# A decoder layer on one core: score maxima added in PSUM by TensorE, C rows copied by ScalarE, seven GpSimd steps instead of eight

## The chip, the cores and the metric

One core of a Trainium2 chip runs the whole kernel. The metric is the device time of one execution in microseconds; the median of the runs is compared. The engines are TensorE (PE in the profile), VectorE (DVE), ScalarE (ACT), GpSimd (POOL) and SyncE (SP, which issues every DMA of this kernel).

## The reference, cut to what matters

Three blocks, each followed by `layernorm(x + block)`, on x of 128 sequences x 64 positions x 128 channels:

```python
# 1. selective state space block, 256 inner channels, 16 states
h  = silu(conv4(x @ W_in_raw) + conv_b);  ts, Bmat, C = split(h @ W_x)
dt = softplus(ts @ W_dt + b_dt)
state[t] = exp(dt * A) * state[t-1] + dt * Bmat * h      # per channel and state
y[t] = sum over states of state[t] * C[t];  out = ((y + h * D) * silu(gate)) @ W_out
# 2. cross attention on ctx, 16 heads of 8
score = q @ k.T / sqrt(8), masked;  p = softmax(score);  out = (p @ v) @ Wo.T + bo
# 3. tanh((x @ weight @ aux1 @ aux2) + bias)
```

The softmax subtracts each row's maximum before the exponential. All of it is float32.

## The kernel before, in words

The 128 sequences go in G = 16 groups of 8, so that one tile has 512 columns (8 sequences x 64 positions). The program is a software pipeline over iterations k = -2 to 18; in iteration k a group is in each of the stages "B" (conv input), "A" (step sizes, B and C rows), "S" (the scans, group k), "T" (output projection and attention of group k-1) and "U", "V" (the rest of group k-2 and k-3). Every engine runs its own list of instructions strictly in order and waits on semaphores; nothing is scheduled at run time.

A group's scans are STEPS = 16 steps (n = 0 to 15). A step takes 4 states of 64 channels: partitions hold (state, channel) pairs, and a step has two tiles of 512 columns, 1024 together. Steps 2p and 2p+1 form pair p; pairs 0 to 3 are the first half of the channels, 4 to 7 the second, and pair p uses the four states of quarter q = p mod 4. In each step:

- ACT (`exp_da`, L744) writes exp(dt A) into PSUM banks 0 and 1 (two instructions). A tile's bank is used again in each step, so exp of step n waits for scan n-1 of that tile.
- POOL (`dbu_of`, L1269) multiplies u_rep by b_rep. It goes up to three steps ahead (three buffers).
- DVE (`scan`, L1064) runs the recurrence, two instructions.
- The states are multiplied by the C rows, 1024 columns, `times_c`: for pairs 0, 2, 4, 6 (eight steps) on POOL (L1279) from `c_rep` in SBUF; for pairs 1, 3, 5, 7 on DVE (L1071) from PSUM bank 2 (C_BANK), which PE fills once a pair with a selection matmul (`selc`, L668).
- PE adds the products over states into the y bank (`add_y`, L544).

Between these stand the other stages' pieces, at fixed step numbers. PE's are in the table PIECES, one list for each n. The parts that the steps below use:

- SP, in this order in an iteration: b_rep of quarters 2 and 3, c_rep of quarter 2, x_in, 16 key blocks (k_bd), dt_rep and u_rep of the second half of group k, x_res, bc_rows (L349 to L381); then it waits for o (ACT's third normalisation, m = 10) and stores it (L384), stores dt and u (L409, L411), loads dt_rep, b_rep quarter 0 and u_rep of the first half of group k+1 (L414 to L419), stores u again, loads b_rep quarter 1 and c_rep quarter 0 (L423, L424) and ctx_in (L427). The b_rep loads at the top of the next iteration wait until POOL has done its dbu of step 15 (L354). `c_rep` has two places, for quarters 0 and 2. All loads go through one queue.
- ACT, at m = 6 to 10: exp 6, qT; exp 7, second normalisation of group k-2 (`x`, L756, which waits for POOL's small rstd instructions of step 6), two softplus of dt with a table load before and after; exp 8, v copies, exp of the probabilities of pair of sequences 0; exp 9, copies of their transposes; exp 10, copies of ctxT and attT, third normalisation (`o`).
- Scores: in slots n = 6, 9, 12, 15 PE writes the scores of a pair of sequences into banks 5 and 6. DVE takes the negated row maxima (`pair_max`, L1033) and adds them into SBUF (`subtract_max`, L1040) at n = 7, 10, 13, 0; ACT's `exp_probs` (L764) works in place in SBUF at m = 8, 11, 14, 1; PE transposes the result (L514) one slot later.

Of the kernel before, what the change touches and what calls it, by code (L numbers as in the profile page):

```python
# [6 lines left out]
def decoder_layer(nc, t, out_dram):  # L7
# [37 lines left out]
    POOL_PAIRS = (0, 2, 4, 6)  # L45

    C_PLACES = sorted({pair % NQ for pair in POOL_PAIRS})

    def by_pool(n):
        return n // 2 in POOL_PAIRS  # L50

    def products(n, pool):
# [4 lines left out]
    DVE_STEPS = STEPS - POOL_STEPS  # L57

# [12 lines left out]

    PIECES = [
# [25 lines left out]
    JOBS = [piece for slot in PIECES for piece in slot if piece[0][-1] != "-"]  # L98

# [14 lines left out]
    def bank_of(name, k):  # L114
        return next(j[1] for j in jobs(k) if j[0] == name)

# [29 lines left out]
    with ctx:  # L146
# [8 lines left out]
        selc = sb("selc", [SSP, NQ, P])  # L155
# [39 lines left out]
        c_rep = sb("c_rep", [P, len(C_PLACES), R])  # L195
# [42 lines left out]
        c_loaded = [sem(f"c{i}_loaded") for i in C_PLACES]  # L238
# [10 lines left out]
        c_ready = sem("c_ready")  # L249
# [6 lines left out]
        exp_ready = sem("exp_ready")  # L256
        f_ready = sem("f_ready")
# [30 lines left out]
        def _(sp):  # L288
# [47 lines left out]
            def load_c(place, group):  # L336

                q = C_PLACES[place]
                last = max(pair for pair in POOL_PAIRS if pair % NQ == q)
                if group > 0:  # L340
                    sp.wait_ge(cs_pool, (group - 1) * POOL_STEPS + products(2 * last + 2, True))
                spread_states(c_rep[:, place, :], NS + N4 * q, group, c_loaded[place])
# [6 lines left out]
            for k in range(-2, G + 3):  # L349
                kk = kinds(k)  # L350
                nxt = (k + 1) % 2
                if "S" in kk:

                    wait(sp, dbu_ready, k * STEPS)  # L354
                    for q in (2, 3):
                        spread_states(b_rep[:, q, :], N4 * q, k, b_loaded[q])
                    load_c(1, k)
# [12 lines left out]
                if "S" in kk:  # L370
# [14 lines left out]
                if k == -1:  # L385
# [14 lines left out]
                    load_c(0, 0)  # L400
                    sp.wait_ge(bank_read[bank_of("dt1", k)], read("dt1", k))
# [3 lines left out]
                elif "A" in kk:  # L405
# [18 lines left out]
                    load_c(0, k + 1)  # L424
                if "S" in kk and k + 1 < G:
# [9 lines left out]
        def _(pe):  # L435
# [21 lines left out]
            def iteration(k, par):  # L457
# [31 lines left out]
                def scores(j):  # L489


                    i = j // 2
                    job(f"sc{j}")
                    wait(pe, bank_read[bank_of(f"sc{j}", k) + 1], read_before(f"sc{j}", bank_of(f"sc{j}", k) + 1, k))
                    first = bank_of(f"sc{j}", k)
                    banks = [ps[:, first, :], ps[:, first + 1, :]]
                    if j == 0:
# [5 lines left out]
                    for b in range(2):  # L503
                        for c in range(2):
                            half = slice(c * HP * HD, (c + 1) * HP * HD)
                            last = mm(banks[c][b * S:(b + 1) * S, :], qT[half, (2 * i + b) * S:(2 * i + b + 1) * S],  # L506
                                      k_bd[half, 2 * i + b, :, :], start=False, stop=True, skip_group_check=True)
                    last.then_inc(work_ready, 1)

                def transpose_probs(j):  # L510
                    bank = job(f"pt{j}")
                    pe.wait_ge(pr_ready, (k - (2 if j >= 6 else 1)) * NP + j // 2 + 1)
# [36 lines left out]
                def piece(name):  # L549
# [74 lines left out]
                    if kind == "sc":  # L624
                        scores(c)
# [22 lines left out]
                def products_of(pair, group):  # L648

                    end = 2 * pair + 2  # L650
                    if by_pool(2 * pair):
                        pe.wait_ge(cs_pool, group * POOL_STEPS + products(end, True))
                    else:
                        pe.wait_ge(cs_ready, group * DVE_STEPS + products(end, False))

# [34 lines left out]
        def _(act):  # L690
# [27 lines left out]
            def iteration(k, par):  # L718
# [27 lines left out]

                def normalise(w, group, src, dst, done):
# [12 lines left out]
                def exp_probs(i):  # L760

                    scored = k - 1 if i == 3 else k
                    act.wait_ge(bank_read[bank_of(f"sc{2 * i}", scored)], read(f"sc{2 * i}", scored))
                    A(pr[:, i % 2, :, :], pr[:, i % 2, :, :], ACT.Exp).then_inc(pr_ready, 1)  # L764
# [159 lines left out]
        def _(dve):  # L924
# [40 lines left out]
            const(V.memset(selc[:, :, :], 0.0))  # L965
# [5 lines left out]
            for e in range(2):  # L971
                const(V.memset(v_bd[e * S:(e + 1) * S, :, :, e * VW + HD:e * VW + HD + 1], 1.0))
            const(V.tensor_copy(selc[DTR:SSP, :, :].rearrange("p q (i c) -> p (q i) c", c=C32),
                                ident[DTR:SSP, DTR + NS:SSP].unsqueeze(2).to_broadcast([2 * NS, NS, C32])))
# [20 lines left out]
            def iteration(k, par):  # L995
# [35 lines left out]
                def pair_max(i, it):  # L1031
                    _, src = scores(i, it)
# [34 lines left out]
                def times_c(n):  # L1067
                    dve.wait_ge(scanned, (k * STEPS + n + 1) * 2)
                    dve.wait_ge(c_ready, k * (DVE_STEPS // 2) + products(n, False) // 2 + 1)
# [90 lines left out]
                def second_t(n):  # L1160
# [4 lines left out]
                    if n in (7, 10, 13):  # L1165
# [187 lines left out]
```

## Time and profile before

| what | value |
|---|---|
| median of 3 runs | 1138.17 us (1132.63 to 1138.94) |
| the profiled execution | 1136.27 us; its span, first to last instruction, 1134.5 us |
| busy, share of the span | DVE 1029.4 us (91%), POOL 1020.4 (90%), PE 901.7 (79%), ACT 736.0 (65%) |
| mean granted TensorE clock | 0.938 of full speed |
| DMA queue of SP | 121842 packets, 132.97 MB, 50.6% of the 16 engines' span |

The profile is one execution. Busy times are those of an engine's own instructions; what ended an engine's idle time is inferred from semaphores. A row of a timeline gives the start and the length of one instruction, or of several of a kind in a row (xN), in us from the start of the span, and in brackets how long the engine was idle before it and what released it. Rows of PE give modelled ends.

### The profile page before, as it was taken

What the parts mean: (1) busy time and instruction counts of PE and PEld (TensorE: products, weight loads), DVE (VectorE), ACT (ScalarE), POOL (GpSimd) and SP (SyncE); (2) the same over time, 40 slices, a digit from 0 to 9 for tenths busy, and PEclk for the clock granted to TensorE, in tenths of its full rate; (3) what the DMA queues carried; (4) which work ended last, traced back from release to release, by engine and by line L of the source; (5) the groups of instructions that cost most, each with busy time, mean ns of one, the idle gap of its engine ahead of it and who ended that gap; (6) DMA issues with size and microseconds to landing.
All of it is one profiled execution on the core that took longest, in us unless ns stands there. A gap on an engine that the chain in (4) does not pass through costs nothing. (4 is left out here: it accounts for less than half of the span.)

```text
span 1134.5 us, 18716 instructions
## 1 busy us (share of the span) xinstructions
PE 901.7 (79%) x6412; PEld 431.8 (38%) x6412; DVE 1029.4 (91%) x1466; ACT 736.0 (65%) x1211; POOL 1020.4 (90%) x584
## 2 busy tenths in 40 slices
PE   5767797888878788887978888787888878786883
PEld 2212243344434334443434344343433434333352
DVE  4688999999999999999999999999999999999951
ACT  3354757658685766867676776867577585856562
POOL 3799999999999999999999999999999999999712
PEclk9768999998999999999999999999999999979896
DMA  4944654744637484553638457253746537274000
GB/s 122 223 114 110 139 124 107 169 94 113 146 82 156 87 194 97 142 134 85 149 73 199 92 145 147 80 139 72 200 92 177 114 87 159 70 159 88 11 19 19
DMA packets 121936, 134.17 MB, mean 118 GB/s; under 512 B 33553, under 2 KB 67826, under 8 KB 121842
## 3 DMA queue, kind: packets, MB, share of 16 engines
q1 hardware_dynamic: 121842, 132.97, 50.6%
q8 instruction: 52, 0.85, 0.3%
q14 instruction: 42, 0.34, 0.1%
HBM read 106.70 MB, written 22.02 MB: 113 GB/s over the span
## 5 line engine op out<-in xcount | busy, mean ns | idle before, releaser
L1064 DVE TENSOR_TENSOR_SCAN st<-ps,dbu 128x512 f32<-128x512 f32 x512 | 594.2, 1205 | 30.1 <-POOL dbu L1269 10.2
L1269 POOL TENSOR_TENSOR dbu<-u_rep,b_rep 128x1024 f32<-128x1024 f32 x256 | 600.3, 2364 | 9.6 <-DMA u_rep<-u_rows 9.6
L744 ACT ACTIVATE ps<-dt_rep,a_rep 128x504 f32<-128x504 f32 x512 | 344.7, 683 | 190.2 <-DVE st L1064 185.8
L1279 POOL TENSOR_TENSOR st<-st,c_rep 128x1024 f32<-128x1024 f32 x128 | 302.6, 2364 | 27.6 <-DVE st L1064 27.6
L544 PE MATMUL ps<-st,ysel 128*32 128x512 f32 x1024 | 158.0, 695 | 78.8 <-DVE st L1071 51.0
L1071 DVE TENSOR_TENSOR st<-st,ps 128x1024 f32<-128x1024 f32 x128 | 155.5, 1215 | 1.9
L565 PE MATMUL ps<-xTp,w_conv 128*128 128x512 f32 x256 | 128.8, 628 | 21.0 <-DVE att L1051 18.0
L764 ACT ACTIVATE pr<-pr 128x1024 f32<-128x1024 f32 x64 | 67.5, 1055 | 74.5 <-DVE pr L1040 74.1
L514 PE MATMUL ps<-ident,pr 128*128 128x128 f32 x512 | 70.5, 282 | 46.6 <-ACT pr L764 45.9
L514 PEld LDWEIGHTS ps<-ident,pr 128*128 128x128 f32 x512 | 57.4, 144 | 88.9 <-issue 86.9
L527 PEld LDWEIGHTS ps<-v_bd,prT 128*64 128x64 f32 x2048 | 65.7, 139 | 52.2 <-issue 39.8
L1033 DVE TENSOR_REDUCE nmax<-ps 128x16 f32<-128x1024 f32 x64 | 77.1, 1205 | 3.4 <-PE ps L506 3.4
L1040 DVE TENSOR_TENSOR pr<-ps,nmax 128x1024 f32<-128x1024 f32 x64 | 78.1, 1220 | 1.7
L565 PEld LDWEIGHTS ps<-xTp,w_conv 128*128 128x128 f32 x256 | 47.0, 197 | 80.5 <-issue 45.4
L527 PE MATMUL ps<-v_bd,prT 128*64 128x18 f32 x2048 | 72.1, 213 | 2.7 <-ACT prT L733 2.7
L588 PE MATMUL ps<-ssp,w_dt 97*128 97x512 f32 x64 | 38.6, 690 | 43.5 <-ACT x L756 41.1
L544 PEld LDWEIGHTS ps<-st,ysel 128*32 128x32 f32 x1024 | 21.3, 113 | 134.0 <-DVE st L1071 62.6
L733 ACT ACTIVATE prT<-ps 128x512 f32<-128x512 f32 x128 | 68.9, 587 | 5.3 <-PE ps L514 4.9
L506 PE MATMUL ps<-k_bd,qT 64*64 64x512 f32 x512 | 71.0, 625 | 0.0
L756 ACT ACTIVATE x<-ps,rstd 128x128 f32<-128x128 f32 x128 | 48.1, 456 | 33.7 <-POOL rstd L1242 33.7
L668 PE MATMUL ps<-ssp,selc 96*128 96x512 f32 x128 | 66.6, 601 | 0.0
L1285 POOL TENSOR_TENSOR u<-dt,h 128x512 f32<-128x512 f32 x32 | 40.7, 1273 | 17.7 <-ACT dt L789 17.7
(125 smaller groups left out, 1133.1 us busy)
## 6 DMA issues: line engine op xcount, KB each, us to landing
dt_rep<-dt_rows SPq DMA_DIRECT2D x124, 256.0 KB, 4.8
u_rep<-u_rows SPq DMA_DIRECT2D x124, 256.0 KB, 7.3
b_rep<-bc_rows SPq DMA_DIRECT2D x256, 64.0 KB, 4.8
dt_rows<-dt SPq DMA_DIRECT2D x32, 256.0 KB, 2.5
u_rows<-u SPq DMA_DIRECT2D x32, 256.0 KB, 3.2
c_rep<-bc_rows SPq DMA_DIRECT2D x128, 64.0 KB, 4.2
x_in<-in_x_dram SPq DMA_DIRECT2D x16, 256.0 KB, 3.1
ctx_in<-in_ctx_dram SPq DMA_DIRECT2D x16, 256.0 KB, 6.6
```

Of the source, the lines that this page charges most:

```text
L506: last = mm(banks[c][b * S:(b + 1) * S, :], qT[half, (2 * i + b) * S:(2 * i + b + 1) * S], k_bd[half, 2 * i + b, :, :], start=False, stop= ...
L514: last = nc.tensor.transpose(bank[:, c * P:(c + 1) * P], pr[:, j // 2 % 2, j % 2, c * P:(c + 1) * P], ident[:, :])
L527: last = mm(bank[b * S:(b + 1) * S, c * 2 * VW:(c + 1) * 2 * VW], src[:, (c % 4) * P + b * S:(c % 4) * P + (b + 1) * S], v_bd[:, 2 * i + b ...
L544: last = mm(ps[j * C32:(j + 1) * C32, Y_BANK, :], ysel[:, :], st[:, states(group, n), c * R:(c + 1) * R], start=False, stop=q == NQ - 1, s ...
L565: mm(ps[:, bank_of(name, k), :], w_conv[:, tap, c * P:(c + 1) * P], xTp[:, par if c == 0 else nxt, :, tap:tap + S], start=tap == 0, stop=F ...
L744: A(batches(da[:, c, :])[:, :, 1:], batches(dt_rep[:, first + c, :])[:, :, 1:], ACT.Exp, scale=a_rep[:, first + c, q:q + 1]).then_inc(exp_ ...
L1033: V.tensor_reduce(nmax[:, i % 2, :], src, AX.X, ALU.max, negate=True).then_inc(max_ready, 1)
L1040: V.tensor_tensor(pr[:, i % 2, :, :].rearrange("p c (h s) -> p (c h) s", s=S), src, nmax[:, i % 2, :].unsqueeze(2).to_broadcast([P, H, S]) ...
L1064: V.tensor_tensor_scan(st[:, states(k, n), c * R:(c + 1) * R], da[:, c, :], dbu[:, (k * STEPS + n) % NDB, c * R:(c + 1) * R], 0.0, ALU.mul ...
L1071: V.tensor_tensor(both, both, ps[:, C_BANK, :].unsqueeze(1).to_broadcast([P, 2, R]), ALU.mult).then_inc(cs_ready, 1)
L1269: Q.tensor_tensor(dbu[:, (group * STEPS + n) % NDB, :].rearrange("p (c r) -> p c r", c=2), u_rep[:, first:first + 2, :], b_rep[:, q, :].un ...
L1279: Q.tensor_tensor(both, both, c_rep[:, place, :].unsqueeze(1).to_broadcast([P, 2, R]), ALU.mult).then_inc(cs_pool, 1)
```

## The change

1. **Maxima.** For pairs of sequences 0, 1 and 2 (PE_SUBS) of every group but the last one's (which is in the tail), DVE only takes the negated maxima. PE adds them to the scores in banks 5 and 6 with two matmuls of the identity on the maxima, broadcast (`less_maxima`, three pieces "sc0", "sc2", "sc4" in slots 7, 10, 13), and ACT's `exp_probs` reads PSUM and writes SBUF. Pair 3 stays as it was.
2. **C rows.** The selection matmul and its constant are gone. `c_rep` has four places, all four quarters are loaded, and ACT copies a quarter from SBUF into C_BANK (`copy_c`) right after exp of step m = 2, 6, 10, 12, 14. Quarter 1 is loaded by SP behind quarter 0, quarter 3 behind the second half's u_rep.
3. **Shares.** POOL does the products of steps 0, 1, 4, 5, 8, 9, 12; step 13 goes to DVE, which now has nine.

```diff
-    POOL_PAIRS = (0, 2, 4, 6)
+    POOL_C = (0, 1, 4, 5, 8, 9, 12)
     def by_pool(n):
-        return n // 2 in POOL_PAIRS
+        return n in POOL_C
+    C_PAIRS = [p for p in range(STEPS // 2) if not (by_pool(2 * p) and by_pool(2 * p + 1))]
...
-        [("sc0", 5, "T"), ("dt1", 7, "A")],
-        [("v", 4, "T")],
+        [("sc0-", 5, "T"), ("dt1", 7, "A")],
+        [("v", 4, "T"), ("sc0", 5, "T")],
...
-        [("ctr", 4, "S"), ("sc2", 5, "T")],
-        [("pv0", 4, "T"), ("ffn", 7, "U")],
+        [("ctr", 4, "S"), ("sc2-", 5, "T")],
+        [("pv0", 4, "T"), ("ffn", 7, "U"), ("sc2", 5, "T")],
...
-        [("xtr", 7, "B"), ("kT", 4, "S"), ("sc4", 5, "T")],
-        [("pv1", 4, "T"), ("conv0-", 7, "B")],
+        [("xtr", 7, "B"), ("kT", 4, "S"), ("sc4-", 5, "T")],
+        [("pv1", 4, "T"), ("sc4", 5, "T"), ("conv0-", 7, "B")],
...
+            def load_c(q, group):
                 if group > 0:
+                    wait(sp, cs_pool, (group - 1) * POOL_STEPS + products(2 * (q + NQ) + 2, True))
+                    wait(sp, c_ready, (group - 1) * len(C_PAIRS) + sum(p <= q + NQ for p in C_PAIRS))
+                spread_states(c_rep[:, q, :], NS + N4 * q, group, c_loaded[q])
...
-                    load_c(1, k)
+                    load_c(2, k)
...
                     spread_channels(u_rep, u_rows, k, 1, u_loaded[1])
+                    load_c(3, k)
...
                     spread_states(b_rep[:, 1, :], N4, k + 1, b_loaded[1])
                     load_c(0, k + 1)
+                    load_c(1, k + 1)
...
+                def less_maxima(i):
+                    first = bank_of(f"sc{2 * i}", k)
+                    pe.wait_ge(max_ready, (k - 1) * NP + i + 1)
+                    for c in range(2):
+                        last = mm(ps[:, first + c, :], ident[:, :],
+                                  nmax[:, i % 2, c * HP:(c + 1) * HP].unsqueeze(2).to_broadcast([P, HP, S]),
+                                  start=False, stop=True, skip_group_check=True)
                     last.then_inc(work_ready, 1)
...
-                    if "S" in kk and n % 2 == 0 and not by_pool(n):
-                        wait(pe, cs_ready, k * DVE_STEPS + products(n, False))
-                        mm(ps[:, C_BANK, :], selc[:, step_of(n)[1], :], ssp[0:SSP, par, :], start=True,
-                           stop=True).then_inc(c_ready, 1)
...
-                        if "S" in kk and n == 2 * pair + (3 if by_pool(2 * pair) else 2):
+                        if "S" in kk and n == 2 * pair + (3 if by_pool(2 * pair + 1) else 2):
...
+                def copy_c(pair):
+                    act.wait_ge(c_loaded[pair % NQ], (k + 1) * N4 * 16)
+                    wait(act, cs_ready, k * DVE_STEPS + products(2 * pair, False))
+                    A(ps[:, C_BANK, :], c_rep[:, pair % NQ, :], ACT.Copy).then_inc(c_ready, 1)
...
+                    if on_pe(i, made):
+                        act.wait_ge(work_ready, ready(name, made))
+                        A(pr[:, i % 2, :, :], ps[:, bank:bank + 2, :], ACT.Exp).then_inc(bank_read[bank], 1)
+                    else:
+                        act.wait_ge(bank_read[bank], read(name, made))
+                        A(pr[:, i % 2, :, :], pr[:, i % 2, :, :], ACT.Exp).then_inc(pr_ready, 1)
...
                     if "S" in kk:
                         exp_da(m)
+                    if "S" in kk and m % 2 == 0 and m // 2 in C_PAIRS:
+                        copy_c(m // 2)
...
-                    if n in (7, 10, 13):
+                    if n in (7, 10, 13) and not on_pe((n - 7) // 3, k):
                         subtract_max((n - 7) // 3, k)
```

## Rows read from the trace of the kernel before

**Rows 1.** One stretch, groups 1 to 14: length, then each engine's busy us (count), clock, DMA.
```profile
124.00:1037.00 913.00, 751.64 (x5553) 362.73 (x5553) 880.87 (x1233) 629.38 (x1030) 879.76 (x486) 0.96 0.55 126
```

**Rows 2.** Timeline of ACT, steps 7 to 10 of one group, then 6 and 7 of the next.
```profile
843.65 1.51 ACT L756 ACTIVATE x<-ps,rstd 128x128 f32<-128x128 f32 x4 [1.13 <-POOL rstd L1242]
...
851.38 1.06 ACT L764 ACTIVATE pr<-pr 128x1024 f32<-128x1024 f32 x1
...
856.99 1.64 ACT L756 ACTIVATE o<-f,rstd 128x128 f32<-128x128 f32 x4
...
903.04 0.69 ACT L744 ACTIVATE ps<-dt_rep,a_rep 128x504 f32<-128x504 f32 x1 [0.29 <-DVE st L1064]
904.01 0.69 ACT L733 ACTIVATE qT<-ps,bq 128x512 f32<-128x512 f32 x1 [0.28 <-PE ps L623]
...
908.81 1.51 ACT L756 ACTIVATE x<-ps,rstd 128x128 f32<-128x128 f32 x4 [1.06 <-POOL rstd L1242]
```

**Rows 3.** Timeline of POOL, from step 13 of one group to step 8 of the next.
```profile
874.31 2.36 POOL L1279 TENSOR_TENSOR st<-st,c_rep 128x1024 f32<-128x1024 f32 x1
876.63 6.99 POOL L1269 TENSOR_TENSOR dbu<-u_rep,b_rep 128x1024 f32<-128x1024 f32 x3
...
899.30 2.35 POOL L1279 TENSOR_TENSOR st<-st,c_rep 128x1024 f32<-128x1024 f32 x1
...
917.22 2.36 POOL L1279 TENSOR_TENSOR st<-st,c_rep 128x1024 f32<-128x1024 f32 x1 [1.55 <-DVE st L1064]
```

**Rows 4.** u_rep of a first half: its four issues, and time from issue to landing.
```profile
L333 SPq DMA_DIRECT2D u_rep<-u_rows x4: 422/432/439, 865.2 to 866.7; - x4
...
DMA to landing us min/median/max: 5.5/6.7/8.1
```

**Rows 5.** Timeline of SP's DMA issues, the same stretch.
```profile
869.54 3.06 SPq L325 DMA_DIRECT2D c_rep<-bc_rows  x4
872.64 0.43 SPq L427 DMA_DIRECT2D ctx_in<-in_ctx_dram  x1
874.37 3.55 SPq L325 DMA_DIRECT2D b_rep<-bc_rows  x8
877.97 1.81 SPq L325 DMA_DIRECT2D c_rep<-bc_rows  x4
```

**Rows 6.** u_rep of a second half: its four issues, and time from issue to landing.
```profile
L333 SPq DMA_DIRECT2D u_rep<-u_rows x4: 302/426/432, 894.2 to 895.5; - x4
...
DMA to landing us min/median/max: 6.3/7.5/9.0
```

**Rows 7.** Groups by line: shapes, count, busy us, mean ns, idle before and releaser.
```profile
L1279 POOL TENSOR_TENSOR st<-st,c_rep 128x1024 f32<-128x1024 f32 x128 | 302.6, 2364 | 27.6 <-DVE st L1064 27.6
L1071 DVE TENSOR_TENSOR st<-st,ps 128x1024 f32<-128x1024 f32 x128 | 155.5, 1215 | 1.9
L1040 DVE TENSOR_TENSOR pr<-ps,nmax 128x1024 f32<-128x1024 f32 x64 | 78.1, 1220 | 1.7
L668 PE MATMUL ps<-ssp,selc 96*128 96x512 f32 x128 | 66.6, 601 | 0.0
L733 ACT ACTIVATE ctxT<-ps 128x512 f32<-128x512 f32 x16 | 9.2, 578 | 0.0
L744 ACT ACTIVATE ps<-dt_rep,a_rep 128x504 f32<-128x504 f32 x512 | 344.7, 683 | 190.2 <-DVE st L1064 185.8
```

**Rows 8.** Timeline of DVE, step 4 of the same group.
```profile
896.68 2.33 DVE L1064 TENSOR_TENSOR_SCAN st<-ps,dbu 128x512 f32<-128x512 f32 x2
```

**Rows 9.** Timeline of PE, slots 7 and 13 of one group.
```profile
848.34 1.62 PE L600 MATMUL ps<-wT,ctxT 128*64 128x64 f32 x32
...
869.95 1.98 PE L565 MATMUL ps<-xTp,w_conv 128*128 128x512 f32 x4
```

**Rows 10.** x_res, the load issued right behind it: time from issue to landing.
```profile
L378 SPq DMA_DIRECT2D x_res<-in_x_dram x1: 432/432/432, 896.0 to 896.0; - x1
...
DMA to landing us min/median/max: 9.0/9.0/9.0
```

More of the change, by code:

```diff
@@ L98, in decoder_layer @@
     JOBS = [piece for slot in PIECES for piece in slot if piece[0][-1] != "-"]
+    PE_SUBS = (0, 1, 2,)
     def states(k, n):
@@ L115, in bank_of, with on_pe, pairs @@
         return next(j[1] for j in jobs(k) if j[0] == name)
+    def on_pe(i, k):
+        return k < G and i in PE_SUBS
+    def pairs(i, k, pe):
+        return sum(on_pe(j % NP, j // NP + 1) == pe for j in range((k - 1) * NP + i + 1))
     def ready(name, k):
@@ L194, in decoder_layer @@
         b_rep = sb("b_rep", [P, NQ, R])
-        c_rep = sb("c_rep", [P, len(C_PLACES), R])
+        c_rep = sb("c_rep", [P, NQ, R])
         dbu = sb("dbu", [P, NDB, 2 * R])
@@ L237, in decoder_layer @@
         b_loaded = [sem(f"b{q}_loaded") for q in range(NQ)]
-        c_loaded = [sem(f"c{i}_loaded") for i in C_PLACES]
+        c_loaded = [sem(f"c{i}_loaded") for i in range(NQ)]
         dt_loaded = [sem(f"dt_half{i}_loaded") for i in range(NH2)]
@@ L256, in decoder_layer @@
         exp_ready = sem("exp_ready")
+        c_ready = sem("c_ready")
         f_ready = sem("f_ready")
@@ L487, in rows_of, with scores @@
                        skip_group_check=True)
[L489 to L495, printed above, removed]
+                def scores(i):
+                    name = f"sc{2 * i}"
+                    job(name)
+                    first = bank_of(name, k)
+                    wait(pe, bank_read[first + 1], read_before(name, first + 1, k))
                     banks = [ps[:, first, :], ps[:, first + 1, :]]
-                    if j == 0:
+                    if i == 0:
                         wait_read("qT")
@@ L507, in scores @@
                                       k_bd[half, 2 * i + b, :, :], start=False, stop=True, skip_group_check=True)
+                    last.then_inc(scored if on_pe(i, k) else work_ready, 1)
+                def less_maxima(i):
[5 more added lines that the diff above has]
+                                  start=False, stop=True, skip_group_check=True)
                     last.then_inc(work_ready, 1)
@@ L511, in transpose_probs @@
                     bank = job(f"pt{j}")
-                    pe.wait_ge(pr_ready, (k - (2 if j >= 6 else 1)) * NP + j // 2 + 1)
+                    made = k - 1 if j >= 6 else k
+                    if on_pe(j // 2, made):
+                        wait_read(f"sc{j // 2 * 2}")
+                    else:
+                        pe.wait_ge(pr_ready, pairs(j // 2, made, False))
                     for c in range(HP // 2):
@@ L623, in piece @@
                         mm(bank, wT[:, 0, :], x1T[:, :], start=True, stop=True).then_inc(work_ready, 1)
-                    if kind == "sc":
-                        scores(c)
+                    if kind == "sc" and (first or not on_pe(c // 2, k)):
+                        scores(c // 2)
+                    elif kind == "sc":
+                        less_maxima(c // 2)
                     if kind == "pt":
@@ L648, in products_of @@
                 def products_of(pair, group):
[L650 to L654, printed above, removed]
+                    for by in {by_pool(2 * pair), by_pool(2 * pair + 1)}:
+                        if by:
+                            pe.wait_ge(cs_pool, group * POOL_STEPS + products(2 * pair + 2, True))
+                        else:
+                            pe.wait_ge(cs_ready, group * DVE_STEPS + products(2 * pair + 2, False))
                 if k >= G:
@@ L1031, in pair_max @@
                 def pair_max(i, it):
-                    _, src = scores(i, it)
+                    made = it - 1 if i == 3 else it
+                    if on_pe(i, made):
+                        bank = bank_of(f"sc{2 * i}", made)
+                        src = ps[:, bank:bank + 2, :].rearrange("p c (h s) -> p (c h) s", s=S)
+                        dve.wait_ge(scored, pairs(i, made, True))
+                    else:
+                        _, src = scores(i, it)
+                    if i >= 2 and on_pe(i - 2, made):
+                        dve.wait_ge(work_ready, ready(f"sc{2 * i - 4}", made))
+                    if i < 2 and made > 1 and on_pe(i + 2, made - 1):
+                        dve.wait_ge(work_ready, ready(f"sc{2 * i + 4}", made - 1))
                     V.tensor_reduce(nmax[:, i % 2, :], src, AX.X, ALU.max, negate=True).then_inc(max_ready, 1)
```

29 lines of the change are left out of this document (9 added, 20 removed).

## The prediction, made before the changed kernel had run

> **What bounds the kernel now.** First the busy time of the long middle stretch, which holds fourteen groups: VectorE is busy 880.87 and GpSimd 879.76 of 913 us [rows 1], 96% each, so 913 / 14 = 65.2 us a group with 62.9 of work on either. That looks as if work taken from both were simply gained. The timelines say what else goes round in the same 65 us; they are read in the order GpSimd, ScalarE, SyncE. The time from one second normalisation on ScalarE to the next, 843.65 to 908.81, is one period, 65.16 us [rows 2]. Three loops close in it.
>
> Loop A, engines alone: GpSimd runs without a gap from the product of step 8 until it has made rstd in step 6, then ScalarE normalises, makes dt and exp 8, VectorE scans step 8, and GpSimd, which has waited 1.55 us for that scan, begins again at 917.22 [rows 3].
>
> Loop B, through DRAM: ScalarE runs without a gap from the normalisation to the end of o at 856.99 + 1.64 = 858.63 [rows 2]; then SyncE stores dt and u and loads them spread out; u_rep's last part, issued at 866.65, lands 8.1 us later, at 874.78 [rows 4]; GpSimd's first dbu of the next group begins at 876.63 [rows 3], 1.85 us after that, and its steps 0 to 6 lead to the next normalisation.
>
> Loop C, SyncE's own list: behind the same o it ends with ctx_in at 872.64 + 0.43 = 873.07, waits for GpSimd until 874.37, a slack of only 1.30 us [rows 5], and then issues without a stop up to the second half's u_rep, last issue 895.54, landing 9.0 later at 904.5 [rows 6]. Nothing of the kernel before needs that early: ScalarE's exp 6 ends at 903.73 [rows 2] and needs nothing of it.
>
> **The change part by part**, by durations of [rows 7].
>
> Subtractions: 3 a group leave VectorE, 3 x 1.220 = 3.66 us; one product comes, 1.215. Net -2.44 a group. On GpSimd one product goes, -2.36. If all of it were gained: some 2.4 a group.
>
> In loop A only part is. Between scan 8 and scan 4 of the next group VectorE has next to no idle time, and it loses there only two subtractions for one product: -1.22. Scan 4 ends at 896.68 + 2.33 = 899.01 [rows 8] and GpSimd's product of step 4 follows at 899.30 [rows 3]; GpSimd could come 2.36 earlier, the scan only 1.22. With a slack of some 0.2 us between them loop A shortens by about 1.4, to 63.8.
>
> PE: the selection matmuls go, 128 instructions by 66.6 / 128 = 0.52 us, two to a product; 15 groups x 3 pairs x 2 banks x 2 = 180 of the same kind come, 94 us for 67. PE is busy 751.64 of 913 [rows 1], so the sum is covered; the place is not. The two new matmuls of a pair are four instructions, as the four convolution matmuls of 1.98 us [rows 9]. In slot 7 they come behind the v matmuls, which end at 849.96 [rows 9], so they end near 851.94, while ScalarE comes to the exponential at 851.38 [rows 2]: it waits 0.55 us (0.65 by four selection matmuls of 0.52), and exp 9, exp 10 and o are queued behind it. VectorE's maximum itself is done well before. Pairs 1 and 2 have a like wait at steps 11 and 14, off loops B and C; if one delays a scan, loop A gets it (some 0.6 us). The exponential has the same 1024 columns, at the same price.
>
> C copies: 5 a group on ScalarE. Between the nearest copy from PSUM, 0.578, and an exp from SBUF into PSUM, 0.683; I take 0.58, being a plain copy. ScalarE has room for 2.9 us (629.38 of 913 busy [rows 1]), except in two places. The copy of step 10 stands before o, where there was no gap: +0.55, as neighbours on ScalarE overlap a little. The copy of step 6 needs quarter 3, which is next.
>
> SyncE: 8 more loads of 64 KB a group. Four for quarter 1 stand between c_rep of quarter 0 and ctx_in: 1.85 us as other c_rep issues (1.81; once 3.06 with a stop [rows 5]). Their wait for copy_c of step 10 is over by then. The 1.30 us of slack are used up, so everything behind moves. Four for quarter 3 stand behind the second half's u_rep. x_res stands there now: issued at 896.02, it lands at 905.0 [rows 10], 0.5 after u_rep. u_rep's own four parts, 256 KB each, land from 900.6 to 904.5 [rows 6], 1.3 apart. So quarter 3, 256 KB in all, lands 0.5 to 1.3 behind u_rep; I take 1.2, near the rate of u_rep's kind of packets: 905.7. ScalarE asks for it at 903.73. **This is the new wait**: in copy_c of step 6, with qT, exp 7 and the second normalisation queued behind it.
>
> The Trainium skill ("DMA: Bandwidth & Descriptors", Anatomy of one DMA) fits a transfer, issued another way than here, as about 2.0 us plus its bytes over 436 GB/s. By that page quarter 3 would land by about 900 and the copy would never wait; the sum would then be that of rival 1 below. Against it stands x_res in the same place, 9.0 us for 256 KB [rows 10].
>
> Sum of loop C with the change: normalisation to end of o 14.98 + 0.55 + 0.55; to the end of ctx_in 14.44 + 1.85; from the first b_rep to u_rep's last issue 21.17; to landing 9.0 + 1.2; then, 0.1 for the signal, the copy 0.58, qT 0.6 and both exp 7 at 1.25 before the next normalisation. That is 16.08 + 16.29 + 21.17 + 10.2 + 2.5 = 66.3 us, against 65.16: +1.1. Loop B becomes 65.16 - 1.85 + 1.1 = 64.4, loop A 63.8; both are shorter than C, so their gains are idle time.
>
> From group 3 on o is stored, and loop C closes from there: 12 periods x 1.1 = +13. In groups 1 and 2 quarter 3 is late too without being behind o, an estimate of +3 for both from the same landing. The last group has one product less on GpSimd, -2.4, and no loop behind it. The start constants, two short instructions of VectorE: nothing, they hide behind the first loads, and without that cover they are no longer than one product, 1.2. Together +14 on the profiled execution's 1136.3, so 1150; the median of the runs shown is 1.9 higher, so 1152.
>
> **The rivals.** (1) Quarter 3 comes in time, or ScalarE's gaps in steps 6 and 7 take up its wait: then loops A and B set the period. For it: from exp 6 to the next normalisation there are 908.81 - 903.73 = 5.08 us, the three pieces and the signal want 2.5, so some 2.5 can be spared [rows 2], and at the old times quarter 3 would land 2.0 after exp 6, just inside. Against it: the 1.85 us of issues and 1.1 of ScalarE, less the slack of 1.30 [rows 5], move it to 3.65. Loop B at 64.4 gives 13 x 0.75 = 10 us and 2 at the end: 1126; with loop A alone, 13 x 1.4 = 18 and 2 give 1118. Faster; the point that decides is whether quarter 3 lands less than those 2.5 us after exp 6. A short landing, as the Trainium skill's fit above has it, would be this case. (2) The two cancel: loop C at 65.2, for instance with quarter 3 landing with x_res and issues without stops, leaves 1138. (3) The queue itself chokes: if the stop of 1.2 us seen in one c_rep issue [rows 5] comes in each group, loop C is 67.5 and the time 1152 + 12 x 1.2 = 1166. (4) TensorE as the bound: the new matmuls hold up add_y and so the scans; PE has 160 us to spare in the stretch [rows 1], so I give it nothing.
>
> **How the numbers follow.** A measurement of this kernel tells 0.5% (5.7 us) from no change. Loop C as summed 0.48, at 1144 to 1162; (3) 0.08; (2) 0.17; (1) 0.27. Slower 0.56, same 0.17, faster 0.27. The likeliest is 1152. The range leaves out the ends of (1) and (3): 1118 to 1168.
>
> **What would show it.** Right: ScalarE idle ahead of the step 6 copy with a c_rep load as releaser, some 2 to 4 us in most groups; SyncE no longer waiting for GpSimd at the first b_rep; GpSimd and VectorE busy about 38 and 35 us less, yet with more idle time; rstd ready before ScalarE asks. Wrong: that copy without a wait, and GpSimd's waits for u_rep or for scans in its place.

## The result, and the profile after

The changed kernel takes 1144.54 us (median of 11 runs, 1140.52 to 1150.08) against 1136.91 for the kernel before (11 runs, 1132.63 to 1138.94). The ratio is 1.0071, 95% interval 1.005 to 1.0093: a little slower, by some 8 us. The profiled execution took 1143.78 us, of which its span is 1141.7; the span before was 1134.5, so the two traces have 7.2 us to explain. (Of one experiment below, the one without maxima on TensorE, two of four runs took 1204 and 1206 us at a lower granted clock, 0.87 against 0.90, and are left out.)

The page of the changed kernel, part 1 and the first line of part 4:

```profile
PE 933.5 (82%) x6464; PEld 435.4 (38%) x6464; DVE 997.5 (87%) x1435; ACT 766.4 (67%) x1291; POOL 983.5 (86%) x568
...
POOL 31%; PE 15%; issue 15%; SPq 11%; DMA 11%; ACT 9%; DVE 8%; DVEq 0%; POOLq 0%; ACTq 0%
```

The work moved as the change says: over the whole span VectorE is busy 31.9 us less than before, GpSimd 36.9 less, TensorE 31.8 more and ScalarE 30.4 more. In the long middle stretch both engines that were at 96% [rows 1] are at 92% now; columns are again length, the busy time of PE, PEld (TensorE's weight loads), DVE, ACT and POOL, clock, DMA share, GB/s:

```profile
124.00:1037.00 913.00, 788.74 (x5588) 369.05 (x5588) 843.63 (x1181) 651.82 (x1093) 835.60 (x466) 0.94 0.55 131
```

VectorE and GpSimd work less, and the kernel is not faster: they wait. The groups by line (of the whole span) and the waits of the same stretch (us in total, times, longest) say for what. First ScalarE's copies and GpSimd's and VectorE's products:

```profile
L775 ACT ACTIVATE ps<-c_rep 128x512 f32<-128x512 f32 x80 | 47.5, 594 | 84.6 <-DMA c_rep<-bc_rows 55.8 <-DVE st L1116 28.8
L1322 POOL TENSOR_TENSOR st<-st,c_rep 128x1024 f32<-128x1024 f32 x112 | 264.5, 2361 | 57.5 <-DVE st L1109 57.3
L1116 DVE TENSOR_TENSOR st<-st,ps 128x1024 f32<-128x1024 f32 x144 | 174.9, 1215 | 19.4 <-ACT ps L775 18.0
```

```profile
ACT ps L775 <- DMA c_rep<-bc_rows: 45.2, 13, 5.3
...
POOL st L1322 <- DVE st L1109: 56.1, 27, 5.0
```

The first wait is new: 13 times, 3.5 us each on average, ScalarE stands ahead of the copy of step 6 because the C rows of quarter 3 are not there; these are groups 2 to 14, every one of them. The products of GpSimd [rows 7] wait twice as long as before (57.5 against 27.6) for scans that are late after it. One such place, on ScalarE's timeline from one second normalisation to the next:

```profile
852.37 1.49 ACT L786 ACTIVATE x<-ps,rstd 128x128 f32<-128x128 f32 x4
...
866.44 1.64 ACT L786 ACTIVATE o<-f,rstd 128x128 f32<-128x128 f32 x4
...
911.01 0.69 ACT L768 ACTIVATE ps<-dt_rep,a_rep 128x504 f32<-128x504 f32 x1 [0.29 <-DVE st L1109]
917.02 0.60 ACT L775 ACTIVATE ps<-c_rep 128x512 f32<-128x512 f32 x1 [5.33 <-DMA c_rep<-bc_rows]
917.56 0.67 ACT L757 ACTIVATE qT<-ps,bq 128x512 f32<-128x512 f32 x1
918.13 1.28 ACT L768 ACTIVATE ps<-dt_rep,a_rep 128x504 f32<-128x504 f32 x2
919.34 1.49 ACT L786 ACTIVATE x<-ps,rstd 128x128 f32<-128x128 f32 x4
```

Where before exp 6, qT and the normalisation followed with 0.3 and 1.1 us between them [rows 2], there are now 5.33 us of nothing; qT, exp 7 and the normalisation stand behind the copy, and the period here is 919.34 - 852.37 = 66.97 us. SyncE's list in the same stretch:

```profile
868.10 0.40 SPq L395 DMA_DIRECT2D out_dram<-o  x1
...
882.69 0.42 SPq L440 DMA_DIRECT2D ctx_in<-in_ctx_dram  x1
883.32 4.76 SPq L336 DMA_DIRECT2D b_rep<-bc_rows  x8
...
905.99 1.86 SPq L344 DMA_DIRECT2D u_rep<-u_rows  x4
907.94 1.76 SPq L336 DMA_DIRECT2D c_rep<-bc_rows  x4
```

It begins 0.02 us after o ends (866.44 + 1.64 = 868.08), no longer waits for GpSimd ahead of b_rep [rows 5], and issues quarter 3 behind u_rep. The landings of the two loads:

```profile
L344 SPq DMA_DIRECT2D u_rep<-u_rows x4: 432/432/432, 906.0 to 907.4; - x4
...
DMA to landing us min/median/max: 6.1/7.2/8.6
```

```profile
L336 SPq DMA_DIRECT2D c_rep<-bc_rows x4: 373/418/422, 907.9 to 909.3; - x4
...
DMA to landing us min/median/max: 7.1/7.3/7.7
```

u_rep's last part lands at 907.4 + 8.6 = 916.0 and quarter 3 at 909.3 + 7.7 = 917.0, as the copy starts. Loop C is closed.

### The profile page after: what moved, and what is told of

Same layout as the page of the kernel before. It is cut to its first block, busy times and chain, and to the rows that moved or that the text cites. A ratio compares the mean times of both kernels' runs of the same rounds, so it can differ in the third digit from the quotient of the medians.

```text
span 1141.7 us, 19200 instructions
## 1 busy us (share of the span) xinstructions
PE 933.5 (82%) x6464; PEld 435.4 (38%) x6464; DVE 997.5 (87%) x1435; ACT 766.4 (67%) x1291; POOL 983.5 (86%) x568
## 4 chain that ended last, share of the span: by engine, by line
POOL 31%; PE 15%; issue 15%; SPq 11%; DMA 11%; ACT 9%; DVE 8%; DVEq 0%; POOLq 0%; ACTq 0%
POOL dbu L1314 18%; POOL st L1322 8%; DMA c_rep<-bc_rows 6%; DVE st L1109 4%; DMA u_rep<-u_rows 4%; SPq L356 4%; SPq L344 4%; SPq L336 3%; PE ps L592 3%; ACT ps L768 2%; PE ps L528 2%; POOL rstd L1281 2%; POOL u L1328 2%; DVE nmax L1078 1%; PE ps L571 1%
## 5 line engine op out<-in xcount | busy, mean ns | idle before, releaser
L1109 DVE TENSOR_TENSOR_SCAN st<-ps,dbu 128x512 f32<-128x512 f32 x512 | 594.6, 1206 | 43.6 <-issue 21.6
L768 ACT ACTIVATE ps<-dt_rep,a_rep 128x504 f32<-128x504 f32 x512 | 340.2, 682 | 87.6 <-DVE st L1109 84.3
L1322 POOL TENSOR_TENSOR st<-st,c_rep 128x1024 f32<-128x1024 f32 x112 | 264.5, 2361 | 57.5 <-DVE st L1109 57.3
L571 PE MATMUL ps<-st,ysel 128*32 128x512 f32 x1024 | 147.7, 652 | 57.2 <-DVE st L1116 36.3
L1116 DVE TENSOR_TENSOR st<-st,ps 128x1024 f32<-128x1024 f32 x144 | 174.9, 1215 | 19.4 <-ACT ps L775 18.0
L592 PE MATMUL ps<-xTp,w_conv 128*128 128x512 f32 x256 | 126.0, 617 | 11.8 <-DVE att L1096 8.8
L775 ACT ACTIVATE ps<-c_rep 128x512 f32<-128x512 f32 x80 | 47.5, 594 | 84.6 <-DMA c_rep<-bc_rows 55.8
L528 PE MATMUL ps<-nmax,ident 128*128 128x512 f32 x180 | 89.4, 619 | 15.3 <-DVE nmax L1078 15.3
L514 PE MATMUL ps<-maskneg,identb 128*128 128x512 bf16 x128 | 41.7, 410 | 64.7 <-ACT qT L757 58.4
L757 ACT ACTIVATE prT<-ps 128x512 f32<-128x512 f32 x128 | 68.9, 589 | 19.0 <-PE ps L541 18.9
L519 PE MATMUL ps<-k_bd,qT 64*64 64x512 f32 x512 | 80.5, 702 | 0.0
L796 ACT ACTIVATE pr<-ps 128x1024 f32<-128x1024 f32 x45 | 46.1, 1024 | 19.2 <-PE ps L528 19.0
```

Of the source, the lines that this page charges most:

```text
L528: last = mm(ps[:, first + c, :], ident[:, :], nmax[:, i % 2, c * HP:(c + 1) * HP].unsqueeze(2).to_broadcast([P, HP, S]), start=False, stop ...
L571: last = mm(ps[j * C32:(j + 1) * C32, Y_BANK, :], ysel[:, :], st[:, states(group, n), c * R:(c + 1) * R], start=False, stop=q == NQ - 1, s ...
L592: mm(ps[:, bank_of(name, k), :], w_conv[:, tap, c * P:(c + 1) * P], xTp[:, par if c == 0 else nxt, :, tap:tap + S], start=tap == 0, stop=F ...
L768: A(batches(da[:, c, :])[:, :, 1:], batches(dt_rep[:, first + c, :])[:, :, 1:], ACT.Exp, scale=a_rep[:, first + c, q:q + 1]).then_inc(exp_ ...
L1109: V.tensor_tensor_scan(st[:, states(k, n), c * R:(c + 1) * R], da[:, c, :], dbu[:, (k * STEPS + n) % NDB, c * R:(c + 1) * R], 0.0, ALU.mul ...
L1116: V.tensor_tensor(both, both, ps[:, C_BANK, :].unsqueeze(1).to_broadcast([P, 2, R]), ALU.mult).then_inc(cs_ready, 1)
```

## The experiments

Theory: loop C alone sets the time, through one new reader of a late load (the copy of step 6); the loads cost nothing in themselves. Rivals: the loads and SyncE's issues cost by themselves; ScalarE's copies and TensorE's added matmuls cost by their places; or engine work still bounds. The period in the table is the mean over ten groups, from the start of the fifth exp 8 to that of the fifteenth, in one profiled execution of each kernel. The ratios are to runs of the kernel before made beside each set (medians 1136.4 to 1138.9).

```
kernel                    median us (range)          ratio to before [95%]     period
before                    1136.91                    -                         65.4
after                     1144.54 (1140.5-1150.1)    1.0071 [1.005, 1.0093]    66.6
c3_early                  1125.51 (1125.2-1127.6)    0.9898 [0.9877, 0.992]    64.9
c_by_pe                   1144.42 (1143.1-1149.8)    1.0074 [1.0052, 1.0097]   66.5
pool8                     1142.38 (1141.2-1147.4)    1.0059 [1.0039, 1.0079]   66.3
spare_loads               1136.73 (1133.6-1139.6)    0.9996 [0.998, 1.0013]    65.6
o_late                    1130.03 (1124.2-1132.5)    0.9928 [0.9902, 0.9954]   65.3
o_late_c3_early           1122.66 (1119.5-1124.6)    0.9867 [0.9828, 0.9905]   64.8
o_late_before             1138.63 (1133.9-1142.8)    1.0013 [0.9989, 1.0036]   65.6
c3_early_no_max           1173.72, 1174.96           -                         68.3
subs12                    1143.95 (1143.0-1146.7)    1.005  [1.0031, 1.0069]   66.4
subs12_o_late_c3_early    1124.88 (1124.0-1126.5)    0.9875 [0.985, 0.9899]    64.7
```

**Quarter 3 loaded earlier.** The four loads go ahead of the second half's dt_rep and u_rep; nothing else differs from the changed kernel.

```diff
                 if "S" in kk:
+                    load_c(3, k)
                     wait(sp, exp_ready, k * STEPS * 2)
...
                     spread_channels(u_rep, u_rows, k, 1, u_loaded[1])
-                    load_c(3, k)
```

> The changed kernel with one thing moved: SyncE's four loads of C quarter 3 stand ahead of the second half's dt_rep instead of behind its u_rep. Theory (the late quarter 3 closes a loop through SyncE of 66.5 us a group): the quarter lands about 13 us earlier, ScalarE no longer waits at the copy of step 6, and the loop through u_rep of the first half (about 64.5 us a group) or the engines' own loop (63.8) sets the period: 1112 to 1130 us. Rival (the new instructions themselves, copies on ScalarE and matmuls on TensorE, cost the time): 1140 to 1148, as the changed kernel.

It came out as the theory has it: 1125.51, 19 us less than the changed kernel and 1.0% less than the kernel before. The copy no longer waits for a load, on ScalarE's timeline:

```profile
898.71 1.28 ACT L768 ACTIVATE ps<-dt_rep,a_rep 128x504 f32<-128x504 f32 x2
899.93 0.58 ACT L775 ACTIVATE ps<-c_rep 128x512 f32<-128x512 f32 x1
900.65 0.69 ACT L757 ACTIVATE qT<-ps,bq 128x512 f32<-128x512 f32 x1
```

And GpSimd now has another wait, of the same stretch:

```profile
POOL dbu L1314 <- DMA u_rep<-u_rows: 26.1, 19, 4.0
POOL st L1322 <- DVE st L1109: 25.7, 24, 2.7
```

Twelve of the 19 waits, 17.8 us, stand at step 0, for the first half's u_rep: that is loop B. The others stand at step 8, for the second half's, which is now issued behind the four loads. The four loads themselves, in their new place, behind the key blocks instead of behind dt_rep and u_rep:

```profile
L336 SPq DMA_DIRECT2D c_rep<-bc_rows x4: 381/421/421, 889.6 to 891.0; - x4
...
DMA to landing us min/median/max: 2.0/2.2/2.3
```

The same 64 KB take 2.0 to 2.3 us here and 7.1 to 7.7 behind u_rep: the place in the queue is the whole price.

**Loads without a reader.** The kernel before, with eight more loads of 64 KB in each group at the two places where the change puts quarters 1 and 3, into a buffer that nobody reads.

```diff
                     spread_channels(u_rep, u_rows, k, 1, u_loaded[1])
+                    load_spare(1, k)
...
                     load_c(0, k + 1)
+                    load_spare(0, k + 1)
```

> The kernel before with only the eight added loads of 64 KB a group, in the places where the changed kernel has them, into a buffer that nobody reads. Theory: the issues and the traffic cost nothing by themselves, since nothing waits for them and SyncE's list has no other late reader: 1133 to 1141 us, as the kernel before. Rival (the added issues or the traffic delay u_rep and key loads): 1143 or more.

0.9996: nothing. The same bytes and SyncE issues that stand in the changed kernel are free here, where no engine asks for them and SyncE has slack [rows 5]. That excludes the traffic as the cost. That they don't choke the changed kernel's list either, as rival 3 of the prediction has it, is shown by the legs of its period: they sum to 66.4 us, not to 67.5 (next section).

**Selection matmuls back on TensorE.** The changed kernel, but C rows come into their bank by the old matmul; no copies, no loads of quarters 1 and 3. The maxima stay on TensorE and the shares of the products as changed.

```diff
+                    if "S" in kk and n % 2 == 0 and n // 2 in C_PAIRS:
+                        wait(pe, cs_ready, k * DVE_STEPS + products(n, False))
+                        mm(ps[:, C_BANK, :], selc[:, step_of(n)[1], :], ssp[0:SSP, par, :], start=True,
+                           stop=True).then_inc(c_ready, 1)
...
-                    if "S" in kk and m % 2 == 0 and m // 2 in C_PAIRS:
-                        copy_c(m // 2)
```

> The changed kernel with its second part undone: TensorE fills the C bank by the selection matmul again, ScalarE's copies and the loads of quarters 1 and 3 are gone; the maxima stay in PSUM and step 13 stays on VectorE. Theory: no late load, no extra issues, no copy ahead of o, so the loops stand at 63.8 to 64: 1112 to 1128 us. Rival (the maxima's wait on TensorE and ScalarE, which is kept here, is the cost): 1138 or more. Second rival (TensorE, now with 180 more matmul instructions than the kernel before, becomes the bound): 1145 or more with TensorE over 90% busy.

A miss: 1144.42, as slow as the changed kernel and in the first rival's range, though loop C has no late load in it any more. Its page, part 1, the chain, and two groups by line:

```profile
PE 981.2 (86%) x6624; PEld 465.1 (41%) x6624; DVE 997.6 (87%) x1437; ACT 728.5 (64%) x1211; POOL 985.2 (86%) x568
...
PE 36%; POOL 27%; DVE 14%; ACT 9%; issue 9%; DMA 3%; SPq 1%; DVEq 0%; POOLq 0%; ACTq 0%
...
L797 ACT ACTIVATE pr<-ps 128x1024 f32<-128x1024 f32 x45 | 46.1, 1025 | 63.3 <-PE ps L525 63.2
...
L1080 DVE TENSOR_REDUCE nmax<-ps 128x16 f32<-128x1024 f32 x64 | 77.4, 1209 | 10.2 <-PE ps L516 10.2
```

TensorE is on 36% of the chain against 15%. The exponential of the probabilities waits 63.3 / 45 = 1.4 us for the maxima's matmul; in the changed kernel it waits 0.43:

```profile
L796 ACT ACTIVATE pr<-ps 128x1024 f32<-128x1024 f32 x45 | 46.1, 1024 | 19.2 <-PE ps L528 19.0
```

How it reaches the scans is on VectorE's timeline, steps 13 and 14 of one group:

```profile
880.41 1.23 DVE L1080 TENSOR_REDUCE nmax<-ps 128x16 f32<-128x1024 f32 x1 [0.73 <-PE ps L516]
...
886.36 1.22 DVE L1118 TENSOR_TENSOR st<-st,ps 128x1024 f32<-128x1024 f32 x1 [0.87 <-PE ps L693]
```

The scores come 0.73 late, the maxima with them, the maxima's matmul behind those, and the convolution and the selection queued behind that matmul 0.87 late. Both waits stand in each of groups 3 to 13; together they are the 1.6 us by which the period is longer than with quarter 3 early (66.5 against 64.9), where neither occurs. So two of the change's parts hang together: the copies on ScalarE make the room on TensorE in which the maxima's matmuls cost far less.

**The eighth product back to GpSimd.**

```diff
-    POOL_C = (0, 1, 4, 5, 8, 9, 12)
+    POOL_C = (0, 1, 4, 5, 8, 9, 12, 13)
```

> The changed kernel with its third part undone: step 13's product goes back to GpSimd, which then has eight, and ScalarE copies four quarters instead of five. Theory: GpSimd is not on the loop that sets the period, so its 2.36 us more a group fall into its idle time but for what u_rep's wait leaves: 1140 to 1152 us. Rival (GpSimd is still the bound): 2.36 x 15 = 35 us more, about 1180. Other rival (VectorE is the bound): 1.2 x 15 = 18 less, about 1126.

1142.38, 2 us below the changed kernel and inside its range, with the copy waiting as before (44.9 us, 14 times). Giving GpSimd 2.36 us a group more costs nothing, and taking 1.2 from VectorE and one copy from ScalarE in the same move gains nothing: none of the three is the bound.

**o stored later.** This cuts loop C at its other end: SyncE's wait for o goes behind the loads for the next group, so that these don't start from o.

```diff
-                if "V" in kk and k < G:
-                    sp.wait_ge(o_ready, k - 2)
-                    sp.dma_start(out_rows[k - 3], o[:, :, :]).then_inc(stored, 16)
...
                     load_c(1, k + 1)
+                if "V" in kk and k < G:
+                    sp.wait_ge(o_ready, k - 2)
+                    sp.dma_start(out_rows[k - 3], o[:, :, :]).then_inc(stored, 16)
```

> The changed kernel with one move on SyncE's list: the store of o, and with it the wait for ScalarE's third normalisation, stands behind the loads of C quarters 0 and 1 instead of ahead of the stores of dt and u. Quarter 3 stays behind the second half's u_rep. Theory (loop through SyncE): with o off the front of the list SyncE comes to the first b_rep early again and waits there for GpSimd's dbu of step 15; from that to the landing of quarter 3 it is 31.9 us, to the next normalisation 2.6 and from there to dbu of step 15 some 30.7, in all 65.2 a group, so the time falls by about 1.3 a group to 1124 to 1137 us, and ScalarE still waits for the quarter at the copy of step 6. Rival (SyncE's order does not matter, the copy's own place does): 1141 to 1148, as the changed kernel.

> The kernel before with o's store moved in the same way and nothing else. Theory: there the engines' own loop (65.2) sets the period and the loop through u_rep had 1.5 us to spare, so nothing is gained: 1132 to 1140 us. Rival (the list of SyncE already bound the kernel before): 1128 or less.

On the changed kernel it takes 14 us off (1130.03), on the kernel before nothing (1138.63, 1.0013). So the wait for o is in the loop that bounds the changed kernel, and in none that bounded the kernel before. On the changed kernel the copy still waits, less (31.8 us, 15 times), because SyncE now stands at b_rep for GpSimd instead (8 b_rep from 872.50, after ctx_in at 868.43):

```profile
ACT ps L775 <- DMA c_rep<-bc_rows: 31.8, 15, 3.7
```

```profile
868.43 0.51 SPq L440 DMA_DIRECT2D ctx_in<-in_ctx_dram  x1
872.50 4.50 SPq L336 DMA_DIRECT2D b_rep<-bc_rows  x8
```

**Both moves.** Neither loop B nor loop C is left in the way; what remains should be loop A.

> Both moves: quarter 3 ahead of the second half's dt_rep, and o's store behind the C loads. Theory: both loops through SyncE are gone, GpSimd no longer waits for u_rep of the first half, and the engines' own loop is left at 63.8 us a group, against 64.6 with the early quarter alone: 1108 to 1120 us. Rival (u_rep's wait only covers a wait for VectorE that is just as long): 1122 to 1128, as with the early quarter alone.

1122.66, the lowest median of all, 1.3% below the kernel before. It is not at the theory's 1108 to 1120 but at the rival's 1122 to 1128. Cutting loop B as well took only 0.1 off the period (64.9 to 64.8, and the two intervals overlap), so GpSimd's wait for u_rep covered a loop of nearly the same length, as the rival says. Loop A was forecast at 63.8. Its waits on GpSimd and VectorE, from 400 to 990 us (nine groups):

```profile
POOL st L1322 <- DVE st L1109: 28.3, 30, 2.0
```

```profile
DVE yg L1123 <- ACT pr L796: 10.3, 9, 1.6
...
DVE stats L1047 <- PE ps L493: 5.1, 7, 0.7
```

GpSimd waits for no load now, only for scans. VectorE has two waits inside the loop: 1.14 us a group between steps 8 and 9, put down to ScalarE's exponential of the first pair's probabilities, and 0.57 in step 6, for the statistics' input from TensorE. ScalarE's side of the first kind:

```profile
843.70 1.02 ACT L796 ACTIVATE pr<-ps 128x1024 f32<-128x1024 f32 x1 [0.63 <-PE ps L528]
844.62 1.29 ACT L768 ACTIVATE ps<-dt_rep,a_rep 128x504 f32<-128x504 f32 x2
```

The exponential waits 0.63 us for the maxima's matmul (L528), and exp 9, for which scan 9 waits, stands behind it. The ends of the scans, taken from the timelines relative to step 8 and averaged over groups 5 to 13, against those of the kernel before: step 9 comes 0.68 later, step 5 then 0.71 earlier, step 6 again 0.33 later, and step 8 of the next group 0.63 earlier. The saved subtractions are there; the two waits take most of them back.

**First pair's maxima back on VectorE**, on both kernels, to see if that wait is what loop A lost.

```diff
-        [("sc0-", 5, "T"), ("dt1", 7, "A")],
-        [("v", 4, "T"), ("sc0", 5, "T")],
+        [("sc0", 5, "T"), ("dt1", 7, "A")],
+        [("v", 4, "T")],
...
-    PE_SUBS = (0, 1, 2,)
+    PE_SUBS = (1, 2)
```

> The changed kernel with the maximum of the first pair of sequences subtracted by VectorE again (step 7), those of pairs 1 and 2 still by TensorE; quarter 3 and o's store where the changed kernel has them. Theory: the first pair's matmuls stood on the loop through SyncE, as ScalarE waited 0.5 us for them ahead of exp 9 and o, while VectorE's subtraction at step 7 falls into a wait for exp 8; without them that loop is 0.5 us shorter in ten groups: 1136 to 1142 us. Rival (VectorE's 1.2 us more count): 1148 or more.

> The same with quarter 3 early and o's store late, so that only the engines' own loop is left; that came out at 64.7 us a group with three pairs on TensorE where 63.8 was reckoned. Theory: the difference is the first pair's wait at step 8, which delays exp 9 and with it scan 9; without it 63.9 to 64.2, so 1110 to 1118 us. Rival (something else fills the loop): 1120 to 1126, as with three pairs. Second rival (VectorE's 1.2 us more count): 1130 or more.

Both theories miss: the kernels stay where they were (1143.95 against 1144.54, 1124.88 against 1122.66, the latter in the first rival's 1120 to 1126). On the changed kernel there was little to take away: in groups 3 to 14 the first pair's exponential waits for TensorE in two, 0.63 us each, and not in the other ten. On the fast kernel the ends of the scans, taken in the same way, show why: at step 9 it gains 0.32 us and at step 6 1.02, but step 8 of the next group comes only 0.08 earlier, since the subtraction of 1.2 us is back between step 6 and step 8. The wait is real and worth about the subtraction that it replaces. For pair 0 it makes no difference who does it.

**No maxima on TensorE**, on the kernel with quarter 3 early: all subtractions are VectorE's again, with nine products.

```diff
-    PE_SUBS = (0, 1, 2,)
+    PE_SUBS = ()
...
-        [("sc0-", 5, "T"), ("dt1", 7, "A")],
-        [("v", 4, "T"), ("sc0", 5, "T")],
+        [("sc0", 5, "T"), ("dt1", 7, "A")],
+        [("v", 4, "T")],
```

(and likewise for pairs 1 and 2)

> The changed kernel with quarter 3 early and its first part undone: VectorE subtracts the maxima again, TensorE has no matmuls for them. What is left is the C rows by ScalarE and step 13 on VectorE. Theory: VectorE now has 1.2 us a group more than in the kernel before and sits on the engines' own loop, which grows to some 66 us: 1138 to 1155 us. Rival (what the maxima save on VectorE is given back in the wait for TensorE): 1122 to 1132, as with the maxima.

1173.72 and 1174.96: the direction is as expected, the size is missed by 19 us. The middle stretch of this kernel, then of the one with the maxima on TensorE:

```profile
124.00:1037.00 913.00, 715.78 (x5267) 344.37 (x5268) 862.68 (x1185) 646.88 (x1064) 817.04 (x453) 0.92 0.53 128
```

```profile
124.00:1037.00 913.00, 794.72 (x5657) 374.19 (x5657) 858.60 (x1212) 662.61 (x1110) 854.76 (x477) 0.95 0.57 134
```

VectorE's busy time in 913 us is nearly the same, 863 and 859: it has 3 x 1.22 = 3.66 us more to do in a group, and the period is 68.3 against 64.9, 3.4 longer. But the added work is not all of the 3.4. VectorE waits 1.3 us in each of 13 groups ahead of the first normalisation's statistics, for TensorE's output projection. The kernel before has this wait once, and the one with the maxima on TensorE never. The waits in this kernel, then in the kernel before:

```profile
DVE stats L1047 <- PE ps L639: 17.0, 13, 1.3
```

```profile
DVE stats L1013 <- PE ps L612: 1.3, 1, 1.3
```

Ahead of the projection stand four matmuls of the convolution. On TensorE's timeline, one group of this kernel, then of the one with the maxima on TensorE:

```profile
573.48 3.68 PE L592 MATMUL ps<-xTp,w_conv 128*128 128x512 f32 x4 [2.25 <-DVE att L1096]
```

```profile
551.98 1.99 PE L592 MATMUL ps<-xTp,w_conv 128*128 128x512 f32 x4 [0.67 <-DVE att L1096]
```

Without the maxima's matmuls TensorE has stood idle for 2.25 us there, and the four run at a granted clock of 0.54, close to the lower of the two levels (1.2 of 2.4 GHz); with them it has stood 0.67 us, and they run at 1.00. In each of groups 2 to 14 the clock there is 0.53 to 0.57 in this kernel and 1.00 in the other. By the ends of the scans, of the 3.4 us some 2.1 arise by step 14, from the subtractions, and 1.4 at step 2, behind this wait. The forecast of 66 us had no such wait, and over 13 groups 1.4 us make 18, about what it missed by. So without the maxima on TensorE the same kernel is 4.3% slower (1174.3 against 1125.5), and VectorE's work is only part of the reason. That the idle time makes the clock fall is read off and was not tried by itself.

## Why the prediction was right or wrong

- **Loop C as the bound, slower by 1.1 a group: right, with luck in the legs.** The period rose from 65.4 to 66.6 over ten groups. Leg by leg, as means over eleven groups of the changed kernel, with the end of u_rep's last issue as the border: normalisation to end of o 16.15 (forecast 16.1), to the end of ctx_in 15.73 (16.3), wait ahead of b_rep 0.07 (none), b_rep to u_rep 22.52 (21.6), from there to the normalisation 11.97 (12.3); 66.4 in all, against 66.3. Two legs miss by more than half a microsecond and cancel: the four loads ahead of ctx_in cost 1.50 and not 1.85 (14.23 before), and the issues from b_rep on, taken from one group, vary from 21.0 to 22.8 between the same eleven groups before.
- **The first leg's agreement is luck.** It was summed as 14.98 + 0.55 for the copy of step 10 + 0.55 for the first pair's exponential, which was to wait for TensorE. That wait is there in two of groups 3 to 14, 0.63 us each, and in the other ten it is 0.02. What goes with the rest of the leg's growth is TensorE's clock. In six of the twelve groups the mean granted clock of the leg is 0.90 or above and the leg takes 15.5 to 15.7 us; in the other six it is 0.80 to 0.87, so TensorE ran part of the time at half of its 2.4 GHz, and the leg takes 16.3 to 17.1. The leg of group 3, then of group 10:

```profile
255.22:270.67 15.45, 13.08 (x128) 6.40 (x121) 14.12 (x14) 15.13 (x28) 13.69 (x7) 1.00 0.01 2
718.62:735.71 17.09, 16.16 (x129) 7.50 (x122) 13.14 (x13) 15.32 (x28) 13.83 (x8) 0.80 0.00 1
```

Just before, TensorE had stood for qT, which is queued behind the late copy, 1.52 us in group 3 and 2.72 in group 10:

```profile
254.24 0.59 PE L514 MATMUL ps<-maskneg,identb 128*128 128x512 bf16 x2 [1.52 <-ACT qT L757]
...
717.76 0.59 PE L514 MATMUL ps<-maskneg,identb 128*128 128x512 bf16 x2 [2.72 <-ACT qT L757]
```

How much of the fall in clock is due to that wait was not tried.

- **The landing of quarter 3: right.** Forecast 1.2 behind u_rep, measured 917.0 - 916.0 = 1.0 in that group, 1.0 to 1.7 over twelve groups. The Trainium skill's fit ("DMA: Bandwidth & Descriptors", Anatomy of one DMA), made for DMAs that GpSimd issues, is about 2.0 us plus the bytes over 436 GB/s; the loads moved ahead of dt_rep agree with it (2.0 to 2.3 us), those behind u_rep do not (7.1 to 7.7), and there the measurement decides. x_res [rows 10] was the right row to go by.
- **The copy's wait: right in place and size**, 13 times 3.5 us, forecast 2 to 4 in most groups. The rest of the list of signs held too: no wait for GpSimd at b_rep, no wait for rstd at the second normalisation, busy time down 36.9 and 31.9 us (forecast 38 and 35).
- **The sum from period to time: mis-sized.** Forecast "12 periods x 1.1 = +13", "+3 for both" groups 1 and 2 and "-2.4" in the last group: +14. The starts of exp 8 in the two traces give: after minus before +4.2 in group 1, +3.2 in group 2, but +0.2 in group 4; then +11.7 in group 14; +7.2 at the end of the span. So the early wait came. That it is gone by group 4 is the kernel before's doing: from group 2 to group 3 it took 67.97 us, where its other periods up to group 14 are 65.2 to 66.3 and the changed kernel took 65.33; its one wait for the output projection, shown above, stands in group 3. Ten periods, not twelve, gave 11.4; and the end gives back 4.5, not 2.4. Of those 4.5 the product is 2.36; what the rest is was not tried. Besides, the base was 1.3 too high: 1138.2 was a median of 3 runs, and that of 11 is 1136.9.
- **Loop B, 64.4: not shown.** With quarter 3 early, GpSimd waits for u_rep, the period is 64.9, and the time of 1125.5 is that of rival 1 with loop B (1126). But with loop B cut too the period is 64.8, so loop A is nearly as long, and the agreement is luck; shown is only that loop B is no longer than 64.9.
- **Loop A, 63.8: wrong by 1.** With both moves it is 64.8. The step that failed is "loop A shortens by about 1.4": the wait of the first pair's exponential for TensorE was put into loop C, as 0.55 on the way to o, but exp 9 stands behind the same instruction and loop A runs through it. By the ends of the scans that costs 0.68 at step 9, and step 6, of which the forecast had nothing, costs 1.04 more (from 0.71 early to 0.33 late). It did not touch the forecast, as loop C was longer.
- **"TensorE as the bound: I give it nothing": wrong as a reason.** It was argued from 160 us of room in the stretch. With the selections left on TensorE the room is still there (86% busy) and the kernel is 18.9 us slower than with copies and quarter 3 early. In the change as made the selections leave, and loop C stays the bound.

## What to carry to other kernels

When a change gives a load a new, earlier reader, read off where the load stands in its queue: here the same 64 KB took 2 or 7 us, and moving four issues in SyncE's list turned 0.7% slower into 1.0% faster. Two engines at 96% are no proof that they bound; list the loops that close in one period, those through the DMA list too, and expect the next ones to be close: here the period went from 66.6 to 64.9 with the first loop cut and to 64.8 with the second. A leg that agrees with its sum may still hold other terms than the sum; look at it group by group, with the clock beside it. When a part of a change is undone for a test, ask what room it had made for the others.

## What the hardware showed that was not expected

- Eight more loads of 64 KB a group, 8.4 MB in all by 128 loads, with their issues on SyncE, cost nothing that can be measured in the kernel before (0.9996, interval 0.998 to 1.0013).
- The copy of 512 columns from SBUF into PSUM on ScalarE takes 0.594 us on average, nearly as the one from PSUM (0.578 [rows 7]).
- TensorE's clock reaches loops in which TensorE looks harmless. With less work it stood idle for 2.25 us ahead of four matmuls; these took 3.68 us at a granted clock of 0.54 instead of 1.99 at 1.00, and VectorE waited 1.3 us behind them in each of 13 groups.
- Work taken from engines at 96% was not time gained: 36.9 us less on GpSimd and 31.9 less on VectorE came with a kernel 0.7% slower.
